# Scans of the last stage read from PSUM, with a second product by [W|-W]

**Profile.** How to read it: one execution, slowest core, us unless ns; L and a number is a source line. 1 busy time by engine, 2 the same in 40 slices (tenths; PEclk the granted TensorE clock), 3 DMA queues, 4 the chain that set the end, 5 groups by cost and what they waited for, 6 DMA issues and landing times.

```text
span 2716.7 us, 57849 instructions
## 1 busy us (share of the span) xinstructions
PE 2300.2 (85%) x13582; PEld 2004.1 (74%) x13582; DVE 2027.1 (75%) x5194; ACT 1147.4 (42%) x4320; POOL 2022.8 (74%) x1970
## 2 busy tenths in 40 slices
PE   2999999999997999989998958787888877887886
PEld 1767777776777899889898847777777777777776
DVE  5887777777777887778787848777777777777774
ACT  1443343334332222222222336555555555555553
POOL 4777777777775777777777747777777777777776
PEclk9766666656668888988889959999989999989998
DMA  2444434444444665666666654443333433333431
GB/s 78 113 109 111 113 108 110 113 111 109 111 109 77 115 114 114 113 114 115 116 116 114 112 113 103 92 92 90 91 91 92 93 91 90 93 91 92 91 91 28
DMA packets 402890, 274.23 MB, mean 101 GB/s; under 512 B 195179, under 2 KB 350976, under 8 KB 402749
## 3 DMA queue, kind: packets, MB, share of 16 engines
q1 hardware_dynamic: 338296, 211.75, 28.3%
q0 software_dynamic: 62720, 61.61, 16.8%
q10 hardware_dynamic: 1830, 0.38, 0.1%
HBM read 184.08 MB, written 92.13 MB: 102 GB/s over the span
## 4 chain that ended last, share of the span: by engine, by line
POOL 33%; issue 23%; DMA 16%; DVE 12%; PE 9%; SPq 5%; ACT 1%; POOLq 1%; DVEq 0%; ACTq 0%
POOL x L598 23%; DMA x<-hop,slots 8%; PE ps L686 7%; POOL out_dram L602 6%; POOL xd L598 5%; DMA rec<-rec_d 4%; DVE ps L1223 2%; DMA slots<-slots_d 2%; DVE hot L1208 1%; DVE x L1375 1%; DVE st L1151 1%; ACT sq L911 1%; DVE st L1159 1%; DMA big<-in_src_dram 1%; DVE z L1362 1%
## 5 line engine op out<-in xcount | busy, mean ns | idle before, releaser
L598 POOL DMA_INDIRECT x<-hop,slots x784 | 839.7, 1071 | 290.5 <-issue 229.5
L911 ACT ACTIVATE sq<-xc 128x64 f32<-128x64 f32 x1176 | 284.2, 243 | 990.0 <-DVE xc L1153 963.7
L602 POOL DMA_INDIRECT out_dram<-z,sidx x392 | 403.9, 1030 | 126.3 <-issue 102.9
L598 POOL DMA_INDIRECT x<-in_x_dram,rec x376 | 383.9, 1021 | 142.2 <-issue 115.0
L598 POOL DMA_INDIRECT xd<-in_x_dram,rec x376 | 362.1, 963 | 114.6 <-issue 106.7
L686 PEld LDWEIGHTS ps<-w,S 65*128 65x128 f32 x1568 | 381.5, 327 | 67.3 <-issue 55.2
L686 PE MATMUL ps<-w,S 65*128 65x64 f32 x1568 | 398.9, 411 | 26.5 <-ACT z L935 24.9
L686 PE MATMUL ps<-table_hi,hot 128*128 128x196 f16 x1568 | 321.8, 272 | 70.3 <-DVE slots L1227 66.1
L686 PE MATMUL ps<-table_lo,hot 128*128 128x196 f16 x1568 | 320.4, 271 | 0.0
L686 PE MATMUL ps<-hot_hi,hot_lo 128*128 128x392 f16 x784 | 263.5, 471 | 23.5 <-DVE hot_hi L1198 19.9
L1151 DVE TENSOR_REDUCE st<-x 128x8 f32<-128x512 f32 (+1 forms) x294 | 175.2, 596 | 135.1 <-DMA x<-in_x_dram,rec 131.7
(11 more groups left out here) (198 smaller groups left out, 4823.0 us busy)
## 6 DMA issues: line engine op xcount, KB each, us to landing
hop<-z SPq DMA_DIRECT2D x196, 128.0 KB, 1.9
x<-xboth_d SPq DMA_DIRECT2D x98, 256.0 KB, 2.6
masks<-masks_d SPq DMA_DIRECT2D x98, 256.0 KB, 3.2
x<-in_x_dram SPq DMA_DIRECT2D x195, 128.0 KB, 2.1
out_dram<-o SPq DMA_DIRECT2D x195, 128.0 KB
kp<-masks_d SPq DMA_DIRECT2D x196, 64.0 KB, 2.6
xboth_d<-x SPq DMA_DIRECT2D x98, 128.0 KB
xboth_d<-xd SPq DMA_DIRECT2D x196, 64.0 KB
```

Of the source, the lines that this page charges most:

```text
L598: pool.indirect_dma_start(dest, None, table, bass.IndirectOffsetOnAxis(ap=index.bitcast(U32), axis=0)).then_inc(done, 16)
L602: pool.indirect_dma_start(table, bass.IndirectOffsetOnAxis(ap=index.bitcast(U32), axis=0), source, None, bounds_check=N - 1, oob_is_err=Fa ...
L911: ins = A(b["sq"][:, k, :], b["xc"][:, k, :], ACT.Square, accum_out=b["st"][:, 1, k:k + 1])
```

**Old kernel.**

| | before |
|---|---|
| time, median of three runs | 2725.91 us |
| the profiled execution's time, and its span | 2718.43 us, 2716.7 us |
| PE busy | 2300.2 us (85%) |
| DVE busy | 2027.1 us (75%) |
| ACT busy | 1147.4 us (42%) |
| POOL busy | 2022.8 us (74%) |
| chain that ended last, by engine | POOL 33%, issue 23%, DMA 16%, DVE 12%, PE 9% |
| window 2200 to 2300 us: PE, DVE, ACT, POOL busy | 80.0, 70.9, 57.2, 78.5 us |
| granted clock of TensorE in that window | 0.91 |

**Reference program.**

```python
h = jnp.maximum(_layernorm(x), 0.0)
x = x + _L0_gnn_ref(h, edge_index, W1, b1, W2, b2)       # two graph convolutions
h = jnp.maximum(_layernorm(x), 0.0)
x = x + _L1_gnn_ref(h, edge_attr_64, edge_index, ...)
# within _L1_gnn_ref:
e = edge_attr @ W_e + b_e
h = jnp.concatenate([x[dst], x[src], e], axis=-1) @ W_pre + b_pre
s = segment_sum(h, dst); mean = s / deg
mean_sq = segment_sum(h * h, dst) / deg
std = jnp.sqrt(relu(mean_sq - mean * mean) + EPS)
mn = where(has_edge, segment_min(h, dst), 0.0)
mx = where(has_edge, segment_max(h, dst), 0.0)
agg = jnp.concatenate([mean, mn, mx, std], axis=-1)
out = jnp.concatenate([agg, agg * (log_deg / avg_log), agg * (avg_log / log_deg)], axis=-1)
out = (jnp.concatenate([x, out], axis=-1) @ W_post + b_post) @ W_lin + b_lin
```

**Change tried.** The bias no longer enters the messages ahead of the scans: it is carried through the final weights into one row (`browc`, added to `f_h`). The sum scan reads `pC`, in whose lower half ScalarE has squared the messages in place. A second product, with `wext` = [W|-W] and the same `catT`, goes to the PSUM bank `pX`, and the scan of the extremes reads it there. `u1`, `u2` and three ScalarE copies are gone, one squaring is left. Both products of a group wait for both scans of the group before. The diff:

```diff
--- before.py
+++ after.py
@@ -225,6 +225,9 @@
         blin_row = sb("blin_row", [1, D])
         brow = sb("brow", [1, 3, D])
         crow = sb("crow", [1, D])
+        bias_top = sb("bias_top", [P, 1])
+        wext = sb("wext", [P, 2, D])
+        browc = sb("browc", [1, 3 * D])
         f_ms = sb("f_ms", [P, 3 * D])
         f_xn = sb("f_xn", [P, 3 * D])
         f_h = sb("f_h", [D + 1, 3 * D])
@@ -313,7 +316,7 @@
         c["cat"] = [sb(f"cat3{s}", [P, TILES, 2 * D]) for s in range(2)]
         c["hd"] = [sb(f"hd3{s}", [P, TILES, D]) for s in range(2)]
         c["hdT"] = L[0]["S"] + L[1]["S"]
-        c["r2"], c["r1"], c["u1"], c["u2"] = big[0:4], big[4:6], big[6:8], big[8:10]
+        c["r2"], c["r1"] = big[0:4], big[4:6]
         c["catT"], c["msT"] = big[10:12]
         c["ms"] = [sb(f"ms3{s}", [P, TILES, 2 * D]) for s in range(2)]
         c["m2"], c["t1"], c["t2"] = L[0]["z"][0:3]
@@ -324,13 +327,13 @@
         rank = L[1]["h8_all"][:, :, :, :].rearrange("p a k f -> p (a k f)")[:, 0:COLS]
         filled = L[0]["h8_all"][:, :, :, :].rearrange("p a k f -> p (a k f)")[:, 0:COLS]
         slot_i, slot_hi, slot_lo = rank.bitcast(I32), filled.bitcast(I32), incl.bitcast(I32)
-        pCat, pC, pH, pR, pM = (ps[:, q, :] for q in range(5))
+        pCat, pC, pH, pR, pM, pX = (ps[:, q, :] for q in range(6))
         pF = ps[:, 6:8, :].rearrange("p b (k n) -> p (b k) n", n=256)
         for t in ("idx_loaded", "target_loaded", "degrees_loaded", "inputs_loaded", "hop2_gathered",
                   "out_stored"):
             c[t] = each_slot(t + "_3")
         for t in ("summed", "rows_read", "squared", "sumsq_ready", "std_ready", "h_ready", "catT_done", "catT_ready", "msg_done", "hdT_done", "sums_in",
-                  "hdT_ready", "msg_ready", "scanned", "back_done", "scaled", "moments_read", "var_ready", "spread_ready",
+                  "hdT_ready", "ext_done", "scanned", "back_done", "scaled", "moments_read", "var_ready", "spread_ready",
                   "msT_done", "msT_ready", "final_done", "out_ready", "order_c", "order_d"):
             c[t] = sem(t + "_3")
 
@@ -710,8 +713,9 @@
                 mm(ps[0:D, 0, j * D:(j + 1) * D], wshT[:, j, :], wlin[:, :])
             mm(ps[0:D, 1, 0:D], wpxT[:, :], wlin[:, :])
             for j in range(3):
-                ins = mm(ps[0:1, 2, 0:D], coef[:, j:j + 1], f_ms[:, j * D:(j + 1) * D], start=j == 0, stop=j == 2)
-            ins.then_inc(s_pe, 1)
+                mm(ps[0:1, 2, 0:D], coef[:, j:j + 1], f_ms[:, j * D:(j + 1) * D], start=j == 0, stop=j == 2)
+            mm(ps[0:1, 6, 0:3 * D], bias_top[:, :], f_ms[:, :], stop=False)
+            mm(ps[0:1, 6, 0:3 * D], sbias2[:, :], f_xn[:, :], start=False).then_inc(s_pe, 1)
 
             pe.wait_ge(s_dv, 3)
             T(ps[0:1, 3, 0:R], cnt[:, GROUP - 1:GROUP], ident[0:R, 0:R])
@@ -871,8 +875,9 @@
                 if before(i, s, SCAN):
                     back(*before(i, s, SCAN))
                 pe.wait_ge(c["catT_ready"], g + 1)
-                need(pe, c["msg_ready"], g)
+                need(pe, c["scanned"], 2 * g)
                 mm(pC[:, :], wcat[:, :, :].rearrange("p a f -> p (a f)"), c["catT"][:, :]).then_inc(c["msg_done"], 1)
+                mm(pX[:, :], wext[:, :, :].rearrange("p a f -> p (a f)"), c["catT"][:, :]).then_inc(c["ext_done"], 1)
 
             turns(pe, step3, 9)
             finals(*divmod(GROUPS - 3, SLOTS))
@@ -898,8 +903,8 @@
             act.wait_ge(s_dv, 2)
             act.dma_start(hop1[DEFAULT:DEFAULT + 1, :], b1relu[:, :]).then_inc(s_def, 16)
             act.dma_start(hop2[DEFAULT:DEFAULT + 1, :], b2all[0:1, :]).then_inc(s_def, 16)
-            act.dma_start(f_h[D:D + 1, :], brow[:, :, :].rearrange("o a f -> o (a f)")).then_inc(s_wrow, 16)
             act.wait_ge(s_dv, 5)
+            act.dma_start(f_h[D:D + 1, :], browc[:, :]).then_inc(s_wrow, 16)
             act.dma_start(w_dense[D:D + 1, :], crow[:, :]).then_inc(s_wrow, 16)
 
             flat3 = lambda t: t.rearrange("p k f -> p (k f)")
@@ -982,21 +987,12 @@
 
                 g = SLOTS * i + s
                 act.wait_ge(c["msg_done"], g + 1)
-                need(act, c["scanned"], 2 * g - 2)
-                A(c["u1"][s % 2][0:D, :], pC[0:D, :], ACT.Identity, bias=bias2[0:D, :])
-                A(c["u1"][s % 2][D:P, :], pC[D:P, :], ACT.Square, bias=bias2[D:P, :]).then_inc(c["sums_in"], 1)
-
-            def extremes_in(i, s):
-
-                A(c["u2"][s % 2][:, :], pC[:, :], ACT.Identity, bias=sbias2[:, :], scale=sign[:, :]).then_inc(
-                    c["msg_ready"], 1)
+                A(pC[D:P, :], pC[D:P, :], ACT.Square).then_inc(c["sums_in"], 1)
 
             def step3(i, s):
                 g = SLOTS * i + s
 
                 def between():
-                    if before(i, s, SCAN):
-                        extremes_in(*before(i, s, SCAN))
                     if before(i, s, SPREAD):
                         spread_root(*before(i, s, SPREAD))
 
@@ -1006,7 +1002,7 @@
                 if before(i, s, SPREAD):
                     spread_out(*before(i, s, SPREAD))
                 act.wait_ge(c["catT_done"], g + 1)
-                need(act, c["msg_done"], g)
+                need(act, c["ext_done"], g)
                 A(c["catT"][:, :], pCat[:, :], ACT.Copy).then_inc(c["catT_ready"], 1)
                 if before(i, s, SCAN):
                     scaled(*before(i, s, SCAN))
@@ -1020,7 +1016,6 @@
 
             turns(act, step3, 9)
             sums_in(*LAST)
-            extremes_in(*LAST)
             rest(*divmod(GROUPS - 2, SLOTS))
             scaled(*LAST)
             rest(*LAST)
@@ -1041,6 +1036,7 @@
             V.memset(weT[:, 0:D], 0.0)
             V.memset(coef[:, :], 0.0)
             V.memset(brow[:, :, :], 0.0)
+            V.memset(bias_top[:, :], 0.0)
             for b in L:
                 for s in range(2):
                     V.memset(b["dT"][s % 2][D:D + 1, :], 1.0)
@@ -1103,7 +1099,10 @@
             V.tensor_tensor(sbias2[:, :], bias2[:, :], sign[:, :], ALU.mult)
             for a in range(2):
                 V.tensor_copy(wcat[D:P, a, :], ps[D:P, 4, D:2 * D])
-            V.tensor_copy(f_ms[:, :], ps[:, 5, 0:3 * D])
+            V.tensor_copy(bias_top[0:D, :], bias2[0:D, :])
+            link(V.tensor_copy(f_ms[:, :], ps[:, 5, 0:3 * D]))
+            V.tensor_copy(wext[:, 0, :], wcat[:, 0, :])
+            V.tensor_scalar(wext[:, 1, :], wcat[:, 1, :], -1.0, None, ALU.mult)
             V.tensor_scalar(f_xn[:, :], ps[:, 6, 0:3 * D], sign[:, :], None, ALU.mult)
             V.tensor_scalar(b1relu[:, :], b1row[:, :], 0.0, None, ALU.max)
             V.tensor_tensor(brow[:, 0, :], ps[0:1, 7, 0:D], blin_row[:, :], ALU.add).then_inc(s_dv, 1)
@@ -1117,6 +1116,7 @@
                                  ALU.add).then_inc(s_dv, 1)
             V.tensor_copy(f_h[0:D, :], ps[0:D, 0, 0:3 * D])
             V.tensor_copy(w_dense[0:D, :], ps[0:D, 1, 0:D])
+            V.tensor_tensor(browc[:, :], ps[0:1, 6, 0:3 * D], brow[:, :, :].rearrange("o a f -> o (a f)"), ALU.add)
             V.tensor_tensor(crow[:, :], ps[0:1, 2, 0:D], brow[:, 0, :], ALU.add).then_inc(s_dv, 1)
             dve.wait_ge(s_pe, 5)
             link(V.tensor_copy(carry_col[:, :], ps[0:R, 5, 0:1]))
@@ -1336,16 +1336,16 @@
                 dve.wait_ge(c["inputs_loaded"][s], 64 * i + 64)
                 need(dve, c["scanned"], 2 * g)
                 need(dve, c["back_done"], g - 1)
-                V.tensor_tensor_scan(c["r1"][s % 2][:, :], c["masks"][s][:, 0, :], c["u1"][s % 2][:, :],
+                V.tensor_tensor_scan(c["r1"][s % 2][:, :], c["masks"][s][:, 0, :], pC[:, :],
                                      c["r1"][1 - s % 2][:, GROUP - 1:GROUP] if before(i, s) else 0.0,
                                      ALU.mult, ALU.add).then_inc(c["scanned"], 1)
 
             def scan_extremes(i, s):
 
                 g = SLOTS * i + s
-                dve.wait_ge(c["msg_ready"], g + 1)
+                dve.wait_ge(c["ext_done"], g + 1)
                 need(dve, c["final_done"], g - SLOTS + 1)
-                V.tensor_tensor_scan(c["r2"][s][:, :], c["masks"][s][:, 1, :], c["u2"][s % 2][:, :],
+                V.tensor_tensor_scan(c["r2"][s][:, :], c["masks"][s][:, 1, :], pX[:, :],
                                      c["r2"][s - 1][:, GROUP - 1:GROUP] if before(i, s) else LOW,
                                      ALU.add, ALU.max).then_inc(c["scanned"], 1)
 
```

**Forecast.** The prediction took GpSimd's back-to-back calls to bound the last stage: 0.95 us over 96 steady groups gives 91 us, less 14 us charged for TensorE, 77 us in all, so 2726 us becomes 2649 us, between 2622 and 2700 us.

**After the run.** Run time went down by 3.1%.

The changed kernel takes 2640.78 us, the median of four runs (2639.87 to 2643.73), against 2724.09 us for the kernel before beside it (2721.1 to 2732.1). The ratio is 0.9692, 95% interval 0.9669 to 0.9714: faster by 83 us. The prediction was 2649 us, between 2622 and 2700 us.

The account below looks back on a forecast made before the run.

Parts of the forecast that it names:

- GpSimd sets the pace of the last stage: Last stage: four gathers and four scatters per 512-edge group run back to back, 11.1 us a group; 0.95 us gain counted.
- What holds the gather up is where the scan reads, and not its 128 partitions: Last stage's two long gathers, 1.51 and 1.44 us, fall to 0.94 us once the scans read one operand from PSUM.
- ScalarE is not on the path: Last stage: ScalarE loses two of its five evacuations in a group, which was to give no gain itself.
- The gain comes in 96 of the 98 groups: Last stage: 0.95 us saved per group, counted over 96 steady groups, 91 us.
- TensorE takes 14 us back for the second product: Last stage: TensorE may come to bind by up to 0.6 us per group; 0.15 us charged, 14 us in all.
- a slack of 1.8 us: Last stage: TensorE's wait for VectorE in each group, against 1.5 us for the second product and the 0.95 us shorter group.
- a better clock: TensorE in the last stage: less idling should raise its clock and shorten its work, so only 0.15 us is charged.
- The sum: Whole kernel: 91 us gained less 14 us charged is 77 us, from 2726 to 2649 us.
- The other outcome that I had allowed for: Last stage: 128-partition scans cause long gathers; 2726 us, or 2740 us if the product delays VectorE; same 0.11, slower 0.07.

**Why the time fell, and where the prediction was right or wrong.**

The main cause: two indirect gathers of GpSimd in each group of the last stage were held up by VectorE's scans, because those scans read both of their tensor operands, mask and messages, from SBUF. With the messages in PSUM the gathers took 0.99 and 0.97 us instead of 1.44 and 1.42 us on average, and as GpSimd runs its eight calls of a group with little but 0.30 us of issue between them, the group shrank from 11.31 to 10.39 us. With only the place of the messages moved and the waits that go with it, ScalarE's copies kept and no second product, the kernel took 2640.9 us; with the whole change, second product, folded bias and waits, but the messages copied back to SBUF, it took 2734.6 us. The kernel before took 2731.8 us beside both. So the place is enough for the gain, and needed for it.

The Trainium skill states this rule in "SBUF — State Buffer", section "Who interferes with whom": a VectorE instruction with two SBUF inputs contends with a GpSimd instruction that reads SBUF. In this kernel a gather reads its row indices from SBUF. The trace agrees: under scans of the same length and the same 128 partitions the gather took 1.51 us with two SBUF inputs and 0.99 us with one.

Point by point:

- **GpSimd sets the pace of the last stage.** Right. The eight calls of a group became 0.93 us shorter, and the group 0.92 us. Forecast was 0.95 us. The group before took 11.31 us and not 11.1 us, which came from counting gathers in only 100 us; the forecast gain doesn't rest on it.
- **What holds the gather up is where the scan reads, and not its 128 partitions.** Right. The scans after the change still cover 128 partitions in 1.27 us.
- **ScalarE is not on the path.** Right. With all its copies kept and only moved to PSUM, the gain was the same, although VectorE then waited 16.7 us in 500 us for ScalarE.
- **The gain comes in 96 of the 98 groups.** A little high. From the first scatter on, 90 groups took 1018.3 us before and 935.8 us after, 82.5 us less; the last seven, of which five have no gathers beside them, took 56.8 and 57.3 us. The forecast of 0.95 us over 96 groups, 91 us, should have been 0.92 us over 90.
- **TensorE takes 14 us back for the second product.** Wrong: no run shows such a cost. I set 1.5 us for the second product, the duration of the first at a granted clock of 0.91, against a slack of 1.8 us that the shorter group would also draw on. Without the second product the kernel took 2645.3 us, no less than with it (2640.8 us). Two things made room. In the profile after, the second product costs 49.0 / 48 = 1.02 us per group. And TensorE's granted clock from 2100 to 2600 us was 0.91 before and 1.00 after, so the first product itself fell from 59.9 / 44 = 1.36 to 54.7 / 48 = 1.14 us. All of TensorE's work in a group took 402.06 us x 11.31 / 500 = 9.09 us before and 440.55 us x 10.39 / 500 = 9.15 us after: the other work shrank by almost as much as the second product added. TensorE still waited 1.26 us per group for VectorE. The prediction did expect a better clock, but counted only 0.45 us per group for it (0.6 us brought down to 0.15 us), where the other work shrank by 1.02 - 0.06 = 0.96 us.
- **The sum.** 77 us were forecast and 83 us measured. The two misses pull opposite ways, a gain set too high by 8 us and a charge of 14 us that never came, so part of the closeness is luck. The 82.5 us of the steady groups and the 83 us of the medians are not the same sum either: the two profiled executions differ by 78.6 us, as the one after reached its first scatter 3.4 us later (1633.4 against 1630.0 us). With only the place moved the first scatter came at 1636.4 us, so this delay doesn't need the changed set-up of the weights.
- **The other outcome that I had allowed for**, gathers held up by the scan's 128 partitions and a time of 2726 us, did not come about.

**What to carry to other kernels.**

Where GpSimd issues indirect DMAs back to back, look at each call's length beside what VectorE ran as the call began: calls of one form with two lengths are the sign. Here, putting the message operand of the scan in PSUM freed the call, even where a ScalarE copy had to write it there; moving the mask instead was not tried. Count the gain over the whole string of calls, since a call that ends earlier lets the next one begin under another operation: with only one of the two scans reading PSUM, the 0.47 us per group that its gather gave back shrank to 0.23 us, and the kernel took 2699.5 us.

**What the runs showed of the hardware.**

The hold-up follows the start of the call, and it is very regular. In the kernel before, between 1800 and 2500 us, every gather that began under the extremes' scan ended 0.75 to 0.80 us after that scan (62 gathers), and under the sum scan 0.77 to 0.81 us (61 of 62; the last began only 0.12 us before the scan's end and took only 0.97 us). The operation that centers the rows, `xc`, also has two SBUF operands, and the 36 scatters that began under it, 0.16 us or more before its end, ended 0.84 to 0.86 us after it. Such scatters are still held up in the kernel after; from its timeline:

```profile
2209.36 0.69 DVE L1153 SCALAR_TENSOR_TENSOR xc<-st,x 128x512 f32<-128x512 f32 x1
...
2209.76 1.14 POOL L605 DMA_INDIRECT out_dram<-z,sidx  x1 [0.30 <-issue]
```

The operation ends at 2210.05, the scatter at 2210.90, 0.85 us later. Scatters of that kernel that began under no VectorE operation took 0.97 to 1.01 us.

An operation that begins later in the call does nothing to it, and isn't delayed either. In the kernel after, a 0.69 us addition of two SBUF operands began 0.78 us into a scatter:

```profile
2207.13 0.99 POOL L605 DMA_INDIRECT out_dram<-z,sidx  x1 [0.30 <-issue]
...
2207.91 0.69 DVE L1375 TENSOR_TENSOR x<-x,x 128x512 f32<-128x512 f32 x1 [2.12 <-DMA x<-hop,slots]
```

The scatter took 0.99 us and the addition its usual 0.69 us. What counts is which begins first, down to a few hundredths of a microsecond: between 1800 and 2500 us of the same kernel, `cat`, with both operands in SBUF, began 0.01 to 0.13 us after 63 of the third gathers, and these took 0.94 or 0.95 us, as if nothing ran beside them.

The Trainium skill's "SBUF — State Buffer", section "SBUF: two separate sides", calls the shared pair of ports an exclusive lock for the whole instruction. For the VectorE side the trace agrees, as the call goes on only when the operation has ended. For the calls measured here it doesn't: 0.78 us into its span a call did not keep the addition out, and `cat` took 0.42 to 0.44 us though it began under a gather. There the measurement decides.

TensorE's clock was new to me as well: a second product cost the kernel no time, and with it the granted clock of the stage was 1.00, its level of 2.4 GHz, instead of 0.95, a mean with stretches at 1.2 GHz. Four profiles, each from 2100 to 2600 us, show two steps. With one product and groups of 11.31 us the clock was 0.91; with the second product but groups of 11.38 us it was 0.95; with one product but groups of 10.40 us, 0.96; with both, 1.00. TensorE was busy for 402, 425, 414 and 441 of the 500 us in them. Each is a single profile, and the busy times alone do not order the clocks: 425 us went with 0.95, 414 us with 0.96.
